# Causal attention: the corner of the transposed probabilities zeroed by GpSimd, transfers of the normalization on the sync queue

### What does this kernel compute?

```python
scale = 1.0 / math.sqrt(DH)
scores = jnp.einsum('bhqd,bhkd->bhqk', q, k) * scale
causal = jnp.tril(jnp.ones((t, t), dtype=bool))
scores = jnp.where(causal[None, None], scores, -jnp.inf)
att = jax.nn.softmax(scores, axis=-1)
y = jnp.einsum('bhqk,bhkd->bhqd', att, v)
```

### Which lines change?

The mask products of the transposed scores go, with their constants. GpSimd writes zeros into the corner above the diagonal of the two heads' probabilities after the exponential, and the value products of a diagonal unit wait for it. GpSimd's transfers for the normalization are issued by the sync queue, in the same loop as the maxima's; GpSimd keeps the multiplication, four segments later. The planner gets a delay of 700 ns from exponential to value products of diagonal units, and no cost of a mask in ST.

```diff
-    LATENCY, LANDED, CLOSE, REACT = 270, 6000, 900, 1000
+    LATENCY, LANDED, CLOSE, REACT, SELECT = 270, 6000, 900, 1000, 700
...
-                    exped[x[0]] = end
+                    n, qc, kt = units[x[0] // 2]
+                    exped[x[0]] = end + (SELECT if kt >= QT * qc else 0)
...
-            ready = stream(start, head_of_T(x), columns, kt >= QT * qc)
+            ready = stream(start, head_of_T(x), columns, False)
...
+            def sums_out(n):
+                for x in range(2):
+                    c = chunk_of[n, x]
+                    sp.wait_ge(o_copied, c + 1)
+                    sp.dma_start(a["o_raw"][n, x], oacc[:, c % 3, :]).then_inc(o_out, 16)
+                    sp.wait_ge(o_out, 16 * (c + 1))
+                if n:
+                    sp.wait_ge(sums_in, 16 * n)
+                if n >= 2:
+                    sp.wait_ge(inverted, n - 1)
+                sp.dma_start(sums[:, n % 2, :], ...).then_inc(sums_in, 16)
+
+            def rows_in(n):
+                sp.wait_ge(inverted, n + 1)
+                sp.dma_start(a["o_inv"][n].rearrange("(p c) -> p c", p=P), rcp[:, n % 2, :]).then_inc(inv_out, 16)
+                sp.wait_ge(inv_out, 16 * (n + 1))
+                if n:
+                    sp.wait_ge(o_in, 96 * n)
+                if n >= 2:
+                    sp.wait_ge(scaled, n - 1)
+                (six loads into scale and attnT, as GpSimd issued them).then_inc(o_in, 16)
+
+            for n in range(NSEG + 2):
+                if n >= 2:
+                    sums_out(n - 2)
+                if n < NSEG:
+                    maxima(n)
+                if n >= 4:
+                    rows_in(n - 4)
...
+            rows_in(NSEG - 2)
+            rows_in(NSEG - 1)
...
             def normalize(n):
-                (the transfers)
                 pool.wait_ge(o_in, 96 * (n + 1))
                 pool.tensor_tensor(out, out, scale[at:at + 32, n % 2, :, :], ALU.mult).then_inc(scaled, 1)
...
+            for c, u in enumerate(diagonal):
+                n, qc, kt = units[u]
+                o = (kt - QT * qc) * P
+                if c:
+                    pool.wait_ge(masked, c)
+                pool.wait_ge(taken, slots["ST", 2 * u + 1] + 1)
+                corner = pt[:, u % RING_P, :, o:o + P]
+                pool.affine_select(out=corner, in_=corner, compare_op=ALU.is_ge, fill=0.0, base=0,
+                                   pattern=[[0, 2], [1, P]], channel_multiplier=-1).then_inc(masked, 1)
+                if u == last_unit[n] and n >= 4:
+                    pool.wait_ge(masked, c + 1)
+                    normalize(n - 4)
+                    pool.wait_ge(scaled, n - 3)
+            for n in range(NSEG - 4, NSEG):
+                normalize(n)
...
-                if diag:
-                    at = slice(64 * j, 64 * j + 64)
-                    for h in range(2):
-                        last = pe.matmul(ps[:, bank, o:o + P], iden[h][at, :], maskT[h][at, :], start=False, stop=(h == 1))
-                last.then_inc(st_done, 1)
+                pe.matmul(ps[:, bank, o:CH], kk[at, b, kt * P:(kt + 1) * P],
+                          q[at, b, qc * CH + o:(qc + 1) * CH], start=True, stop=True).then_inc(st_done, 1)
...
                     n, qc, kt = units[u]
+                    if kt >= QT * qc:
+                        pe.wait_ge(masked, diagonal.index(u) + 1)
```

More of the change, by code:

```diff
@@ L1629, in attention @@
             item += 1
+    diagonal = [u for u, (n, qc, kt) in enumerate(units) if kt >= QT * qc]
+    last_unit = {n: u for u, (n, qc, kt) in enumerate(units)}
     first_unit = {}
@@ L1651, in attention @@
         mask = [sb(f"mask_q_k{h}", [P, P], BF16) for h in range(2)]
-        maskT = [sb(f"mask_k_q{h}", [P, P], BF16) for h in range(2)]
+        masked = sem("at_masked")
         consts, cleared, ones_in = (sem("at_" + n) for n in ("consts", "cleared", "ones_in"))
@@ L1705, in _ @@
                                  k.ones[0:MROWS, :].unsqueeze(1).to_broadcast([MROWS, NT, P])).then_inc(ones_in, 16)
-            for n in range(NSEG):
-                maxima(n)
+            def sums_out(n):
[8 more added lines that the diff above has]
+                    sp.wait_ge(inverted, n - 1)
+                sp.dma_start(sums[:, n % 2, :],
+                             a["o_raw"][n].rearrange("x (g r) (b c) -> x g r b c", r=32, c=16)[:, :, HD]).then_inc(sums_in, 16)
+            def rows_in(n):
+                p, (qa, qb) = n // 4, SEGMENTS[n]
+                at = 32 * (p % 4)
+                sp.wait_ge(inverted, n + 1)
[5 more added lines that the diff above has]
+                    sp.wait_ge(scaled, n - 1)
+                for j in range(2):
+                    here = slice(at + HD * j, at + HD * (j + 1))
+                    inv = a["o_inv"][n].rearrange("(x g t) -> g x t", x=2, g=2)[j]
+                    sp.dma_start(scale[here, n % 2, :, :], inv.unsqueeze(0).to_broadcast([HD, 2, CH])).then_inc(o_in, 16)
+                    for x, qc in enumerate((qa, qb)):
+                        sp.dma_start(k.attnT[here, p // 4, qc * CH:(qc + 1) * CH].rearrange("d (h c) -> d h c", h=2),
+                                     a["o_raw"][n, x].rearrange("(j h r) c -> j r h c", j=2, h=2)[j, 0:HD]).then_inc(o_in, 16)
+            for n in range(NSEG + 2):
[5 more added lines that the diff above has]
+                    rows_in(n - 4)
                 if n == 1:
@@ L1715, in _ @@
             for h in range(2):
-                for t in (iden[h], mask[h], maskT[h]):
+                for t in (iden[h], mask[h]):
                     pool.memset(t[:, :], 0.0).then_inc(consts, 1)
-            pool.wait_ge(consts, 6)
+            pool.wait_ge(consts, 4)
             for h in range(2):
@@ L1726, in _ @@
                                        base=64 * h, pattern=[[-1, P]], channel_multiplier=1).then_inc(consts, 1)
-                    pool.affine_select(out=maskT[h][rows_, :], in_=maskT[h][rows_, :], compare_op=ALU.is_ge, fill=MASKED,
-                                       base=-64 * h, pattern=[[1, P]], channel_multiplier=-1).then_inc(consts, 1)
             def normalize(n):
@@ L1732, in normalize @@
                 at = 32 * (p % 4)
[L1733 to L1744, removed]
                 pool.wait_ge(o_in, 96 * (n + 1))
@@ L1747, in normalize @@
                 pool.tensor_tensor(out, out, scale[at:at + 32, n % 2, :, :], ALU.mult).then_inc(scaled, 1)
[L1749 to L1762, removed]
+            for c, u in enumerate(diagonal):
[13 more added lines that the diff above has]
+                normalize(n)
         @block.tensor
         def _(pe):
-            pe.wait_ge(consts, 18)
+            pe.wait_ge(consts, 12)
             pe.wait_ge(cleared, 2)
@@ L1805, in scores_T @@
                 o = max(0, kt - QT * qc) * P
-                diag = kt >= QT * qc
                 at = slice(64 * j, 64 * j + SROWS + MROWS)
-                last = pe.matmul(ps[:, bank, o:CH], kk[at, b, kt * P:(kt + 1) * P],
-                                 q[at, b, qc * CH + o:(qc + 1) * CH], start=True, stop=not diag)
-                if diag:
-                    at = slice(64 * j, 64 * j + 64)
-                    for h in range(2):
-                        last = pe.matmul(ps[:, bank, o:o + P], iden[h][at, :], maskT[h][at, :], start=False, stop=(h == 1))
-                last.then_inc(st_done, 1)
+                pe.matmul(ps[:, bank, o:CH], kk[at, b, kt * P:(kt + 1) * P],
+                          q[at, b, qc * CH + o:(qc + 1) * CH], start=True, stop=True).then_inc(st_done, 1)
             def values(g):
```

### What did one profiled run look like?

One profiled execution on the slowest core, in us unless ns is written; L12 is line 12 of the kernel. 1 busy time (PEld: TensorE's weight loads), 2 busy tenths in 40 slices (PEclk: granted clock), 3 DMA queues, 4 the chain that ended last, 5 costly groups with the idle time before them and its releaser, 6 DMA issues. The chain is left out here.

```text
span 3535.7 us, 65923 instructions
## 1 busy us (share of the span) xinstructions
PE 3178.0 (90%) x24563; PEld 1956.8 (55%) x24563; DVE 2727.4 (77%) x4155; ACT 2063.1 (58%) x3890; POOL 1009.7 (29%) x1021
## 2 busy tenths in 40 slices
PE   7888886799996799999999999999999568999997
PEld 4544444688885544344444444444444247888886
DVE  7999998443337668989888888988895067888888
ACT  5777772454443335677787888888888422333333
POOL 4999992455441100011111111111110300000000
PEclk8799997799998858899999999999999889999999
DMA  3232002322216730030303030303000000000001
GB/s 125 85 110 75 22 18 89 126 77 88 76 41 222 178 42 4 8 50 13 50 15 47 13 50 15 50 15 50 15 13 10 24 4 19 13 9 13 13 9 48
DMA packets 135540, 171.86 MB, mean 49 GB/s; under 512 B 59841, under 2 KB 99009, under 8 KB 133296
## 3 DMA queue, kind: packets, MB, share of 16 engines
q1 hardware_dynamic: 117104, 133.11, 15.1%
q0 software_dynamic: 17408, 33.76, 3.1%
q10 hardware_dynamic: 768, 1.57, 0.3%
HBM read 103.05 MB, written 65.54 MB: 48 GB/s over the span
## 5 line engine op out<-in xcount | busy, mean ns | idle before, releaser
L1910 DVE TENSOR_REDUCE row_max<-psum 128x2 f32<-128x1024 f32 (+2 forms) x1152 | 1272.0, 1134 | 195.5 <-PE psum L1784 135.4
L1863 ACT ACTIVATE probs_T<-psum 128x512 f32<-128x512 f32 (+3 forms) x2304 | 1155.9, 563 | 333.7 <-PE psum L1808 184.4
L1828 PE MATMUL psum<-probs_T,v_all 128*17 128x256 f32 (+1 forms) x8704 | 694.9, 387 | 6.4 <-issue 6.4
L1784 PE MATMUL psum<-k_rows,q_rows 48*128 48x512 f32 (+3 forms) x2304 | 650.3, 470 | 37.8 <-DVE row_max L1910 21.8
L1808 PE MATMUL psum<-q_rows,k_rows 50*128 50x512 f32 (+3 forms) x2304 | 676.8, 434 | 1.5 <-DMA q_rows<-max_parts 1.5
L1808 PEld LDWEIGHTS psum<-q_rows,k_rows 50*128 50x128 f32 x2304 | 330.5, 191 | 250.5 <-ACT probs_T L1863 207.1
L390 POOL TENSOR_TENSOR h_times_a<-h_ring,a_turned 128x512 f32<-128x512 f32 x441 | 452.4, 1069 | 58.4 <-ACT h_ring L462 58.4
L2158 PE MATMUL psum<-x_T,w_part 128*128 128x512 f32 x1632 | 403.3, 396 | 23.6 <-POOL w_part L2218 23.6
L1784 PEld LDWEIGHTS psum<-k_rows,q_rows 48*128 48x128 f32 x2304 | 278.9, 194 | 260.1 <-issue 164.6
L462 ACT ACTIVATE h_ring<-psum 128x512 f32<-128x512 f32 x592 | 351.8, 598 | 115.3 <-DVE psum L406 105.8
L406 DVE TENSOR_TENSOR psum<-psum,h_times_a 128x512 f32<-128x512 f32 x588 | 375.2, 692 | 4.6 <-POOL h_times_a L390 3.7
(11 more groups left out here) (243 smaller groups left out, 3478.0 us busy)
## 6 DMA issues: line engine op xcount, KB each, us to landing
w_raw<-in_w SPq DMA_DIRECT2D x16, 1024.0 KB, 5.2
qk_rows<-qk_split SPq DMA_DIRECT2D x64, 256.0 KB, 3.1
q_rows<-qk_rows SPq DMA_DIRECT2D x42, 256.0 KB, 11.5
k_rows<-qk_rows SPq DMA_DIRECT2D x42, 256.0 KB, 17.3
x_spread<-x_rows SPq DMA_DIRECT2D x592, 16.0 KB
x_rows<-stream SPq DMA_DIRECT2D x8, 1024.0 KB, 6.1
outbox<-zeros SPq DMA_DIRECT2D x8, 1024.0 KB, 6.7
got<-outbox SPq DMA_DIRECT2D x16, 512.0 KB, 7.2
```

The lines of the kernel that those rows point to most:

```text
L1784: last = pe.matmul(ps[:, bank_of_S(s, j), 0:width], q[at, b, i * P:(i + 1) * P], kk[at, b, mm * CH:mm * CH + width], start=True, stop=not ...
L1828: last = pe.matmul(ps[at:at + HD + 1, 7, lo:HALF], k.v[:, kt, 2 * (n // 4) + j, :], pt[:, u % RING_P, j, HALF * half + lo:HALF * (half + 1 ...
L1863: act.activation(pt[:, u % RING_P, j, o:CH], ps[:, S_BANKS + at_item % RING_ST, o:CH], ACT.Exp, scale=SCALE).then_inc(taken, 1)
L1910: dve.tensor_reduce(mx[:, n % 4, heads[0]:heads[-1] + 1, QT * c + i % QT, mm], ps[:, banks, 0:width], AX.X, ALU.max).then_inc(maxed, 1)
```

### How fast was the old version?

| | before |
|---|---|
| time, median of 3 runs | 3518.86 us (3513.8 to 3546.38) |
| profiled execution, its time | 3537.44 us |
| profiled execution, its span | 3535.7 us |
| TensorE busy | 3178.0 us (90%) |
| VectorE busy | 2727.4 us (77%) |
| ScalarE busy | 2063.1 us (58%) |
| GpSimd busy | 1009.7 us (29%) |
| products masking S (line 1790) and ST (line 1813) | in attention alone, 1242 to 2789 us |

### Did it help?

New time over old: 0.9912, so faster.

The changed kernel takes 3505.2 us (median of 20 runs, 3484.73 to 3544.37) against 3534.03 us before (20 runs, 3513.8 to 3554.98): a ratio of 0.9912, interval 0.9893 to 0.993. On 3534 us that is 31 us less, between 25 and 38. The forecast was 40 us less and 3478 us, range 3448 to 3512; its 3478 us counted from the 3518.86 us of three runs, 15 us under the median of the twenty.

What follows compares the result with a forecast made beforehand. TensorE and VectorE were taken to share attention's bound, VectorE setting the pace away from the diagonals. Freed products -35, selects +5 and the end -10 summed to -40 us, near 3478 us, range 3448 to 3512.

Steps and rivals of the forecast that it cites:

- The freed products: 256 diagonal units: removed mask products cost TensorE 0.23 us each, 59 us; some 60% expected back, 35 us.
- The end: Last copy out of PSUM to last scaling, 33 us bare: transfers issued by another queue give back 10 us.
- The loss: 256 GpSimd selects before value products, 0.5 to 0.7 us each, mostly covered, also behind the normalization: 5 us lost.
- The strongest way to the other side: Diagonal units: selects take 1 us or more, TensorE waits 102 us, kernel 3552 us; slower by over 1% had 0.09.

### Why the prediction held, and which of its terms did not

The main cause of the 31 us is the end of the stage; the freed TensorE time comes second. The stretch from the last copy out of PSUM to the next stage's first product went from 43.0 to 22.6 us, 20.4 us less, and a kernel with only the transfers moved to the sync queue shows the same 22.5 us and was 21 us faster (11 to 32). The freed products gave 17.8 us by the traces, of which a wait in the last two chunks took back 5.2. Whole times don't rank the two: with the mask products alone left out the kernel was 21 us faster too (11 to 31).

**The end, forecast at 10 us, was 20.4.** I had taken the overlap of the scalings with the next segment's transfers, and quicker issues, for 10 us, out of 33 us in which TensorE stands. Those 33.35 us became 19.49, so this part gave 13.9 us: a round of store, six loads and scaling took 8.8 us on one engine and 4.3 us once the sync queue prepared the next round's transfers during the scaling. The step that failed is the bound of the stretch: I ended it with the last scaling at 2822.68 us. The next stage's first load was issued 6.95 us later, 0.31 us later in the changed kernel, which gave the other 6.6 us. In the records GpSimd's drain at the stage's end takes 9.08 us with its last scaling of 2.34 us inside, and 2.44 us where the sync queue issues the transfers. It took 2.79 us when GpSimd had issued four loads 1.5 ms earlier, so a few early issues don't cause it; number or nearness wasn't separated. The Trainium skill, page "DMA: Bandwidth & Descriptors", section "SWDGE vs HWDGE vs iDMA", says that for transfers issued by GpSimd a program on it computes the descriptors, while those of SyncE come from hardware. The trace agrees in direction: six loads took GpSimd 3.06 us to issue, the sync queue 2.50.

**The freed products, forecast at 35 us of 59, gave 17.8.** 0.23 us of TensorE for each of 256 diagonal units was read rightly. Expecting 60% of it back was the mis-sized step. Attention is 64 chunks, each 512 queries of a pair of heads. In 47 of them, behind the start and without a pair being loaded, with 188 diagonal units, the changed kernel is 9.0 us shorter, 0.05 us a unit; with the masks merely left out of the kernel before, 11.8 us, 0.06 a unit. And most of the 9.0 is not won at the diagonals one by one: 6.1 lie in chunks 10 to 16, where the new order of work has five reductions of 1.22 us less for VectorE, while four later stretches with 112 diagonal units give back 1.55 us, 0.014 a unit. In every kernel without mask products the order of work had changed too, so how much the products and how much the order gave wasn't tested. In eight middle chunks, where 32 units lost 7.4 us of products for 1.4 us of time, weight loads waited for the exponentials for 26.1 + 24.0 us, before 21.0 + 20.1, and for the reductions 7.7 us, before 4.9. VectorE is busy for 161 of 181 us there and ScalarE for 147, so little is left that a faster TensorE could have; which of the two holds it wasn't separated, and the longer waits were those for ScalarE. Another 8.8 us came from the first two chunks, 26.98 us before and 18.16 after. They begin at the lower of the two levels of TensorE's clock, and it rose to the upper one 25.8 us after the first transposed product before, 24.0 with the transfers alone moved, 10.2 in the changed kernel, and 9.9 to 14.7 in all other kernels without mask products. Products at half clock, and a rise that comes some 10 to 15 us sooner, go with so large a gain in 12 units, 8 of them diagonal; why it rose sooner wasn't tested.

**The loss, forecast at 5 us, was 5.2, and of the kind named.** The last two chunks went from 11.34 to 16.52 us. The forecast was 5 us for GpSimd's zeroing of the corners (the selects) between exponential and value products, also behind the scaling on the same engine. A select takes 406 ns, less than the 0.5 to 0.7 us assumed, and its latency is hidden elsewhere: leaving all selects out moved 47 chunks by 0.8 us. A scaling of 2.35 us ahead of the last segment's selects held TensorE, and right behind that wait the granted clock fell, to 0.60 and 0.76 in these two chunks; with the scaling put four selects later the clock stayed at 1.00 and they took 11.43 us. How the 5.2 us divide into waiting and clock wasn't separated.

Sum of what repeats in the traces: -20.4 - 9.0 - 8.8 + 5.2 = -33 us, inside the measured 25 to 38. Chunks 2 to 8 and six chunks with loads, 52 diagonal units, are not in it; single traces differ too much there. The forecast of 40 us less was near by luck: an end sized 10 us too small stood beside products sized 17 us too large. The change was by 0.9%, just within the 1% that I had given 0.35, and not beyond it, as I had thought likelier. The strongest way to the other side, TensorE standing 0.4 us for each select, 102 us in all, did not come about: the 0.8 us above is what 188 of them cost.

**What a single trace would have told wrongly.** In the two traces the last copy out of PSUM came only 8.4 us sooner after the span's start. TensorE stopped for 1.6 to 5.3 us at a time while a pair of heads was loaded, twice in the trace of the kernel before, three times in that of the changed one and four times in that without selects; at each stop a block of its instructions landed 1.6 to 2.0 us before the end of the stop. It then ran at half clock for a while: 0.50 in the window from 2440 to 2450 us, and that chunk took 54.2 us where 40 are usual. With the loads left out the stops were gone and the kernel 27 us faster than the changed one by the ratios. Six chunks of this kind took 251 to 276 us in kernels that hardly differ, and chunks 2 to 8 took 243 to 279: 279 in the three traces in which the clock granted over them was 0.69, 243 to 255 in the five in which it was 0.79 to 0.82. Whether the change makes either likelier stays open.

### What carries over to other kernels?

When a full engine is relieved, ask how busy the others are in that stretch without it: TensorE was busy in all of a 200 us window, and still gave back only 0.05 us of each 0.23 on average, and 0.01 in the settled middle. Measure a bare end to the next stage's first instruction, past the last busy row; a hardware queue for the transfers can shorten both the rounds and the drain. And on an engine that stands between two others, keep long work behind the short work that someone waits for.

### What did the runs show that I had not expected?

- GpSimd's drain at the end of a stage holds everyone for 6.7 us (9.08 with the last scaling's 2.34) where it issued the stage's normalization transfers, and nearly nothing (2.44) where it didn't.
- Large loads delay TensorE's own instructions: at the stops a 16384-byte packet on the instruction queue took 1.7 to 2.0 us, TensorE stopped for up to 5.3 us, and behind the three stops of the changed kernel's trace the clock was at its lower level for 13.7, 13.7 and 23.9 us. Without these loads the time fell by 27 us.
- Behind a wait of 1 us for a select, in the second to last chunk, TensorE's clock was at its lower level for 10.2 us, and the two chunks took 16.5 us instead of 11.4.
- Chunks 2 to 8 have the same order of work on TensorE in the changed kernel and in four variants of it. The changed one took 243 us there, the one with a few early issues 251 us, the other three 279 us; the granted clock in chunk 4 was 0.72, 0.67 and three times 0.54. What decides it wasn't found.
